# A selective-scan mixer: the injected term in PSUM, the readout on GpSimd with C broadcast by DMA

**Trace summary.** The page is one execution under the profiler, slowest core; times in us unless marked ns, Lnnn a source line. Parts: engine busy times, 40 slices in busy tenths (PEclk is TensorE's granted clock), DMA queues, the critical chain, the costliest instruction groups (busy, mean ns, idle before and its releaser), DMA issues.

```text
span 719.5 us, 6644 instructions
## 1 busy us (share of the span) xinstructions
PE 597.8 (83%) x1729; PEld 327.3 (45%) x1729; DVE 560.1 (78%) x629; ACT 339.4 (47%) x520; POOL 335.0 (47%) x170
## 2 busy tenths in 40 slices
PE   4999998888787876876999987887788668769996
PEld 3666644444433543433665543443354324436663
DVE  2352649999999999999536599999999999993111
ACT  3554676344645434333246843454654334324442
POOL 1042423465475753465633155744668445546022
PEclk9999999699988967889899988988888878889999
DMA  8600301000000003000003101000000030000400
GB/s 256 184 2 0 118 0 61 30 30 0 1 1 0 0 1 118 0 0 1 0 3 117 60 21 38 0 0 1 0 0 0 0 118 0 0 0 0 163 0 15
DMA packets 16188, 24.10 MB, mean 33 GB/s; under 512 B 2214, under 2 KB 10844, under 8 KB 16156
## 3 DMA queue, kind: packets, MB, share of 16 engines
q1 hardware_dynamic: 16156, 23.76, 10.0%
HBM read 22.58 MB, written 1.18 MB: 33 GB/s over the span
## 4 chain that ended last, share of the span: by engine, by line
DVE 32%; PE 22%; issue 8%; ACT 1%; DVEq 1%; POOLq 0%; POOL 0%; ACTq 0%
DVE state L819 19%; PE ye_ps L545 9%; PE z_ps L586 8%; DVE read L827 5%; DVE inject L777 4%; PE c_ps L602 2%; DVE y_part L709 1%; DVE dtu L811 1%; PE b_ps L602 1%; PE ms_ps L656 1%; PE ms_ps L619 0%; DVE u L799 0%; DVE xres L770 0%; DVE dt L807 0%; PE fs_ps L565 0%
## 5 line engine op out<-in xcount | busy, mean ns | idle before, releaser
L457 ACT ACTIVATE hid<-z_ps,vec_cols 128x512 f32<-128x512 f32 x256 | 174.2, 685 | 264.0 <-PE z_ps L586 262.8
L545 PE MATMUL ye_ps<-hid,w 128*128 128x512 f32 x512 | 283.9, 642 | 1.3 <-DVE y_sum L709 1.2
L403 POOL TENSOR_TENSOR y_ssm<-y_ssm,read 128x1024 f32<-128x1024 f32 x64 | 177.4, 2771 | 221.8 <-DVE read L827 221.8
L819 DVE TENSOR_TENSOR_SCAN state<-decay,inject 128x512 f32<-128x512 f32 x128 | 262.5, 2089 | 0.3
L586 PE MATMUL z_ps<-f_xhi,w_hi 128*128 128x512 f32 x256 | 177.3, 693 | 1.1 <-ACT f_xhi L434 1.1
L392 POOL TENSOR_TENSOR y_sum<-y_sum,y_part 128x512 f32<-128x512 f32 x56 | 96.1, 1716 | 114.3 <-DVE y_part L709 113.9
L545 PEld LDWEIGHTS ye_ps<-hid,w 128*128 128x128 f32 x512 | 105.6, 207 | 32.8 <-issue 6.1
L586 PE MATMUL z_ps<-f_xlo,w_hi 128*128 128x512 f32 x256 | 110.5, 432 | 2.6 <-DVE f_xlo L724 2.6
L586 PE MATMUL z_ps<-f_xhi,w_lo 128*128 128x512 f32 x256 | 110.1, 430 | 0.0
L467 ACT ACTIVATE decay<-dt,a_neg 128x512 f32<-128x512 f32 x128 | 85.0, 712 | 20.0 <-DVE state L819 17.9
L602 PE MATMUL b_ps<-bc,spread 64*128 64x512 f32 x64 | 35.5, 554 | 70.4 <-DVE inject L777 70.3
(11 more groups left out here) (97 smaller groups left out, 377.0 us busy)
## 6 DMA issues: line engine op xcount, KB each, us to landing
mask_bc<-mask_dram SPq DMA_DIRECT2D x32, 512.0 KB, 4.9
w<-in_L_ffn_W_dram SPq DMA_DIRECT2D x4, 512.0 KB, 6.9
xres<-in_L_attn_x_dram SPq DMA_DIRECT2D x4, 256.0 KB, 6.3
decay<-in_L_ffn_W_dram SPq DMA_DIRECT2D x4, 256.0 KB, 4.0
inject<-in_L_ffn_W_dram SPq DMA_DIRECT2D x4, 256.0 KB, 6.6
out_dram<-xres SPq DMA_DIRECT2D x4, 256.0 KB, 7.6
state<-in_L_attn_in_proj_w_dram SPq DMA_DIRECT2D x1, 256.0 KB
outp_sb<-n_L_attn_out_proj_w_dram SPq DMA_DIRECT2D x1, 128.0 KB
```

Of the source, the lines that this page charges most:

```text
L403: nc.gpsimd.tensor_tensor(y_ssm[:, :, :], y_ssm[:, :, :], read[:, st % 2, :, :], ALU.add)\
L457: nc.scalar.activation(hid[:, st % NHB, :], z_ps[st % 2][:, :], ACT.Relu, bias=vec_cols[:, st:st + 1]).then_inc(f_relu, 1)
L545: nc.tensor.matmul(ye_ps[e % 2][:, :], w2[:, e, ht, :], hid[:, i % NHB, :], start=(ht == 0), stop=(ht == HT - 1)).then_inc(f_down, 1)
L819: nc.vector.tensor_tensor_scan(state[:, st % 2, h, :], decay[:, st % 2, h, :], inject[:, st % 2, h, :], 0.0, ALU.mult, ALU.add).then_inc(m ...
```

**Old kernel.**

| what | value |
| --- | --- |
| median of 3 runs | 721.97 us (721.94 to 722.43) |
| span of the profiled execution | 719.5 us |
| TensorE matmul busy | 597.8 us (83%) |
| VectorE busy | 560.1 us (78%) |
| ScalarE busy | 339.4 us (47%) |
| GpSimd busy | 335.0 us (47%) |
| chain that ended last, by engine | VectorE 32%, TensorE 22%, issue 8% |
| mean share of the DMA engines | 10.0% of the span |

**Reference program.**

```python
proj = xb @ x_proj_w                       # xb: silu of a causal depthwise convolution
dt = softplus(proj[..., :DT_RANK] @ dt_proj_w + dt_proj_b)
b  = proj[..., DT_RANK:DT_RANK + D_STATE]
c  = proj[..., DT_RANK + D_STATE:]
a  = -exp(A_log)
def step(state, ts):
    u_t, dt_t, b_t, c_t = ts
    da  = exp(dt_t[:, :, None] * a)
    dbu = dt_t[:, :, None] * b_t[:, None, :] * u_t[:, :, None]
    state = da * state + dbu
    y_t = einsum('bds,bs->bd', state, c_t)
    return state, y_t
y = (ys + D_param * xb) * silu(z)
return y @ out_proj_w
```

**Patch.**

- TensorE no longer spreads C; its bank of PSUM now holds the injected term (`i_ps`, one half of the channels, one buffer), written and scanned by VectorE half by half.
- The rows of C are copied out of PSUM by ScalarE, written to DRAM, and broadcast to all partitions by DMA, four states at a time into two buffers (`c_bc`). For that, the rows of the projection are moved to partitions 0, 32 and 64.
- The product of state and C moves from VectorE to GpSimd, which does it for state n and then adds the product of state n - 1 to `y_ssm`.
- The loop of two iterations is written out in the program of every engine.

```diff
-        inject = sb("inject", [P, 2, NH, T])
+        ROW_B, ROW_C, ROW_DT = 0, 32, 64
+        XROWS = ROW_DT + R
+        c_rows = sb("c_rows", [ROW_C + S, T])
+        CHUNK = 4
+        c_bc = sb("c_bc", [P, 2, CHUNK, T])
+        c_dram = nc.dram_tensor("c_dram", (2, S, T), f32).ap()
-        c_ps = pb("c_ps")
+        i_ps = pb("i_ps")
...
-            with fori(0, 2) as k:
+            for k in range(2):
...
 # SyncE
+            def c_chunk(m, c):
+                if c >= 2:
+                    sp.wait_ge(m_read, S * m + CHUNK * (c - 1))
+                elif m > 0:
+                    sp.wait_ge(m_read, S * m - CHUNK * (1 - c))
+                sp.dma_start(c_bc[:, c % 2, :, :].rearrange("p s t -> p (s t)"),
+                             c_dram[m % 2, CHUNK * c:CHUNK * (c + 1), :].rearrange("s t -> (s t)").partition_broadcast(P))\
+                    .then_inc(c_in[c % 2], 16)
+            def step_m(st, m, h2, w):
+                if st == "xproj":
+                    sp.wait_ge(m_crow, m + 1)
+                    sp.dma_start(c_dram[m % 2], c_rows[ROW_C:, :]).then_inc(c_out, 16)
+                if st == "log":
+                    sp.wait_ge(c_out, 16 * m + 16)
+                    c_chunk(m, 0)
+                if st == "soft":
+                    c_chunk(m, 1)
+                if st in (5, 9):
+                    c_chunk(m, (st + 3) // 4)
...
 # GpSimd
+            def accumulate(m, st):
+                if st == 0:
+                    pool.wait_ge(m_skip, m + 1)
+                else:
+                    pool.wait_ge(m_sum, S * m + st)
+                pool.wait_ge(m_read, S * m + st + 1)
+                nc.gpsimd.tensor_tensor(y_ssm[:, :, :], y_ssm[:, :, :], read[:, st % 2, :, :], ALU.add).then_inc(m_sum, 1)
                 if isinstance(st, int):
-                    if st == 0:
-                        pool.wait_ge(m_skip, m + 1)
-                    else:
-                        pool.wait_ge(m_sum, S * m + st)
-                    pool.wait_ge(m_read, S * m + st + 1)
-                    nc.gpsimd.tensor_tensor(y_ssm[:, :, :], y_ssm[:, :, :], read[:, st % 2, :, :], ALU.add)\
-                        .then_inc(m_sum, 1)
+                    n = S * m + st
+                    pool.wait_ge(m_scan, NH * n + NH)
+                    pool.wait_ge(c_in[st // CHUNK % 2], 16 * (S // CHUNK // 2 * m + st // CHUNK // 2 + 1))
+                    if n >= 2:
+                        pool.wait_ge(m_sum, n - 1)
+                    c_row = c_bc[:, st // CHUNK % 2, st % CHUNK, :].unsqueeze(1).to_broadcast([P, NH, T])
+                    nc.gpsimd.tensor_tensor(read[:, st % 2, :, :], state[:, st % 2, :, :], c_row, ALU.mult).then_inc(m_read, 1)
+                    if st >= 1:
+                        accumulate(m, st - 1)
+                    if st == S - 1:
+                        accumulate(m, st)
...
 # ScalarE, step "xproj"
+                    if m > 0:
+                        act.wait_ge(c_out, 16 * m)
+                    nc.scalar.copy(c_rows[ROW_C:, :], ms_ps[ROW_C:ROW_C + S, :]).then_inc(m_crow, 1)
...
 # TensorE
-                if isinstance(st, int):
-                    if st >= 1 or h2 == 1:
-                        pe.wait_ge(m_read, S * m + st)
-                    spread_row(c_ps, S + st, h2).then_inc(m_C, 1)
                 if isinstance(st, tuple) and st[0] == "B":
-                    pe.wait_ge(m_inject, S * m + st[1])
+                    pe.wait_ge(m_inject, NH * (S * m + st[1]))
                     spread_row(b_ps, st[1], h2).then_inc(m_B, 1)
...
 # VectorE
-            def inject_step(m, s):
-                dve.wait_ge(m_B, S * m + s + 1)
-                nc.vector.tensor_tensor(inject[:, s % 2, :, :], dtu[:, :, :], halves(b_ps), ALU.mult).then_inc(m_inject, 1)
                 if isinstance(st, int):
                     n = S * m + st
-                    dve.wait_ge(m_inject, n + 1)
+                    dve.wait_ge(m_B, n + 1)
                     for h in range(NH):
+                        if NH * n + h:
+                            dve.wait_ge(m_scan, NH * n + h)
+                        nc.vector.tensor_tensor(i_ps[:, :], dtu[:, h, :], b_ps[:, :], ALU.mult).then_inc(m_inject, 1)
+                        dve.wait_ge(m_inject, NH * n + h + 1)
                         dve.wait_ge(m_decay, NH * n + h + 1)
+                        if n >= 2 and h == 0:
+                            dve.wait_ge(m_read, n - 1)
                         nc.vector.tensor_tensor_scan(state[:, st % 2, h, :], decay[:, st % 2, h, :],
-                                                     inject[:, st % 2, h, :], 0.0, ALU.mult, ALU.add).then_inc(m_scan, 1)
-                    if st + 1 < S:
-                        inject_step(m, st + 1)
-                    dve.wait_ge(m_scan, NH * n + NH)
-                    dve.wait_ge(m_C, n + 1)
-                    if st >= 2 or h2 == 1:
-                        dve.wait_ge(m_sum, S * m + st - 1)
-                    nc.vector.tensor_tensor(read[:, st % 2, :, :], state[:, st % 2, :, :], halves(c_ps), ALU.mult).then_inc(m_read, 1)
+                                                     i_ps[:, :], 0.0, ALU.mult, ALU.add).then_inc(m_scan, 1)
```

More of the change, by code:

```diff
@@ L66, in macaron_kernel @@
         convb_half = sb("convb_half", [P, NH])
-        xproj_sb = sb("xproj_sb", [P, NH, 2 * S + R])
-        dtw_sb = sb("dtw_sb", [2 * S + R, DI])
+        ROW_B, ROW_C, ROW_DT = 0, 32, 64
+        XROWS = ROW_DT + R
+        xproj_sb = sb("xproj_sb", [P, NH, XROWS])
+        dtw_sb = sb("dtw_sb", [XROWS, DI])
         alog_sb = sb("alog_sb", [P, NH, S])
@@ L75, in macaron_kernel @@
         outp_half = sb("outp_half", [P, NH, D])
-        spread = sb("spread", [4 * S, 2 * S, P], f32r)
+        spread = sb("spread", [4 * S, S, P], f32r)
         neg_half = sb("neg_half", [P, TT])
@@ L120, in macaron_kernel @@
         bc = sb("bc", [4 * S, 2, T], f32r)
-        dt_low = sb("dt_low", [2 * S + R, T])
+        dt_low = sb("dt_low", [XROWS, T])
+        c_rows = sb("c_rows", [ROW_C + S, T])
+        CHUNK = 4
+        c_bc = sb("c_bc", [P, 2, CHUNK, T])
         dt = sb("dt", [P, NH, T])
@@ L129, in macaron_kernel @@
         dt_lin, dt_abs = conv, conv_th
-        w1_stage = [buf[:, i, :, :].rearrange("p h t -> p (h t)")[:, j * H:(j + 1) * H]
-                    for buf in (decay, inject) for i in range(2) for j in range(NH * T // H)]
+        w1_stage = [decay[:, i, :, :].rearrange("p h t -> p (h t)")[:, j * H:(j + 1) * H]
+                    for i in range(2) for j in range(NH * T // H)]
+        w1_stage += [c_bc[:, 0, j, :] for j in range(4)]
         in_stage = state[:, 0, 0, 0:2 * DI]
         m_norm = conv[:, :, :].rearrange("p h (q d) -> p (h q) d", d=D)
+        c_dram = nc.dram_tensor("c_dram", (2, S, T), f32).ap()
         mask_dram = nc.dram_tensor("mask_dram", (3, E, T), f32).ap()
@@ L180, in macaron_kernel @@
         m_dtproj, m_soft, m_dt, m_dtu = sem("m_dtproj"), sem("m_soft"), sem("m_dt"), sem("m_dtu")
-        m_B, m_C, m_decay, m_inject = sem("m_B"), sem("m_C"), sem("m_decay"), sem("m_inject")
+        m_crow, c_out, c_in = sem("m_crow"), sem("c_out"), [sem("c_in0"), sem("c_in1")]
+        x_pad = sem("x_pad")
+        m_B, m_decay, m_inject = sem("m_B"), sem("m_decay"), sem("m_inject")
         m_scan, m_read, m_sum = sem("m_scan"), sem("m_read"), sem("m_sum")
@@ L279, in macaron_kernel, with run @@
         assert last_side(FIRST)[0] == last_side(LOOP)[0]
-        def run(step_f, step_m, fori):
+        def run(step_f, step_m):
             for i, (_, st, n) in enumerate(FIRST):
@@ L337, in _ @@
             xpv = x_proj_w.rearrange("(h p) r -> p h r", p=P)
-            sp.dma_start(xproj_sb[:, :, 0:2 * S], xpv[:, :, R:R + 2 * S]).then_inc(ld_mix, 16)
-            sp.dma_start(xproj_sb[:, :, 2 * S:], xpv[:, :, 0:R]).then_inc(ld_mix, 16)
-            sp.dma_start(dtw_sb[2 * S:, :], dt_proj_w).then_inc(ld_mix, 16)
+            sp.wait_ge(x_pad, 1)
+            for row, col, width in ((ROW_B, R, S), (ROW_C, R + S, S), (ROW_DT, 0, R)):
+                sp.dma_start(xproj_sb[:, :, row:row + width], xpv[:, :, col:col + width]).then_inc(ld_mix, 16)
+            sp.dma_start(dtw_sb[ROW_DT:, :], dt_proj_w).then_inc(ld_mix, 16)
             sp.dma_start(alog_sb[:, :, :], A_log.rearrange("(h p) s -> p h s", p=P)).then_inc(ld_mix, 16)
@@ L357, in step_f @@
                         .then_inc(mask_in[c], 16)
-            run(step_f, lambda *_: None, sp.Fori)
+            def c_chunk(m, c):
[17 more added lines that the diff above has]
+                    c_chunk(m, (st + 3) // 4)
+            run(step_f, step_m)
             for b in range(B):
@@ L371, in _ @@
             pool.wait_ge(const_set, 2)
+            nc.gpsimd.memset(xproj_sb[:, :, :], 0.0).then_inc(x_pad, 1)
             def normalise(src, mv, var, rstd, norm, ln, power, normed, n):
@@ L411, in step_m @@
                     nc.gpsimd.tensor_tensor(y_ssm[:, :, :], y_ssm[:, :, :], zg[:, h2], ALU.mult).then_inc(m_y, 1)
```

(66 more changed lines are left out.)

**Forecast.** VectorE set the pace at 6.6 us a state; after the change GpSimd would, at 4.7. The gain's ceiling was 1.8 us a state, 118 us over 64 states; keeping about half gave 658 us, range 618 to 695.

**Outcome.** The edit hardly moved the run time (+0.42%).

The changed kernel takes 725.12 us (median of 4 runs, 724.34 to 726.78) against 722.04 us before. The ratio is 1.0042, with a 95% interval of 1.0027 to 1.0056: it is slower by 0.4%, where 658 us was forecast. The profiled execution has a span of 723.0 us.

The account below looks back on a forecast made before the run.

Parts of the forecast that it names:

- The scan joins the operations that do not suffer beside GpSimd: VectorE's scans in each state: with inject in PSUM, about 1.16 us each instead of 2.09 on average.
- Half injects of 0.65 us: VectorE, per state: two half injects of some 0.65 us, half of 1.19 plus a fixed part, an estimate.
- GpSimd operations of 2.37 us: GpSimd, per state: a product and a sum of 2.37 us, 4.7 us in all.
- The pace passes to GpSimd: In the states: GpSimd at 4.7 us a state sets the pace, VectorE needing 3.6 us plus short waits.
- about half of the ceiling of 118 us is kept: Over 64 states: gain at most 1.8 us a state, 118 us, of which about half should remain.
- GpSimd's backlog reaches TensorE through the epilogues: At the epilogues: GpSimd's backlog delays TensorE, one reason for keeping only half the gain; no separate size given.
- C's broadcast is loaded a chunk ahead and hides: DMA broadcast of C: loaded a chunk ahead, it should hide; no cost was put on it.
- Unrolling is worth little: The loop of two iterations written out: worth little; no size given in the prediction.
- The way to a slower kernel, a scan that still contends: Scan from PSUM still contends: GpSimd pays 3.29 us twice, 6.6 us a state, about 760 us; chance of slower 0.07.

**Why the prediction was wrong.**

The main cause of the outcome is an order of steps that the change left alone. TensorE spreads B's row for the next state just before the step of this state, and there it waits until VectorE has used the old row. In the changed kernel that use ends only with the third of the four operations of this state's step. TensorE stands still for it, 127 us in all against 70 us before, and VectorE then waits for TensorE's expert products, 88 us against 64. With the spread moved behind the state's step, and nothing else, these waits were 39 and 68 us, and the changed kernel took 670.66 us instead of 725.12. A late DMA is the second cause: with the second chunk of C's rows issued some 40 us earlier (alone), it took 710.83 us. With both edits it took 654.68 us.

- **The scan joins the operations that do not suffer beside GpSimd, at 1.16 us: right.** It measured 1.22 us, against 2.09 before. With inject put back in SBUF, the rest of the work divided as in the change and the second chunk of C issued early, it measured 2.48 us and the kernel took 748.86. The Trainium skill states the rule in "SBUF — State Buffer", section "Who interferes with whom": a VectorE instruction with two inputs in SBUF contends with a GpSimd instruction that reads SBUF; one with at most one such input, outside the two-port performance modes, does not. The trace agrees: 2.48 us with `decay` and `inject` both in SBUF, 1.22 us with `inject` in PSUM.
- **Half injects of 0.65 us and GpSimd operations of 2.37 us: right.** They measured 0.69, 2.36 and 2.42 us.
- **The pace passes to GpSimd, and about half of the ceiling of 118 us is kept: the step that failed.** It added up busy time per engine, allowed VectorE some short waits, put TensorE's wait for VectorE at nothing, and let the three engines run side by side as freely as the sum allows. In the stretch from 500 to 560 us no engine was busy over 45 of 60 us. GpSimd stood idle 121 us before its products, so it did not set the pace. The profile before had the clue: TensorE already waited 70 us for inject and 27 us for the read product, at two fixed places in its program. With the spread moved and the chunk of C issued early, the pace did pass to GpSimd for long runs of states: it was busy 56 of 60 us in that stretch (48 were forecast), with 4.87 us from product to product, and the kernel took 654.68 us. That this lies near 658 us is in part luck: "about half" was a guess that no sum of the prediction worked out.
- **GpSimd's backlog reaches TensorE through the epilogues: hardly in the changed kernel, but right once the larger wait was gone.** Before and after the change TensorE waited 2.2 us for the experts' sum; for the gate product with which GpSimd ends a mixer it waited 0.9 us before and 14.0 after. With the spread of B's row moved, these two waits were 26.4 and 31.1 us.
- **C's broadcast is loaded a chunk ahead and hides: wrong.** The transfer itself is short (4.6 us in the median from issue to landing, for 1 MB), but its issue stood behind a mask load in SyncE's queue until 141.79 us, and GpSimd waited about 13 us for it in each iteration. Issued early, it made the kernel 14.3 us faster.
- **Unrolling is worth little: right.** The kernel before with only its loop written out took 723.62 us, 1.0015 of before (1.0005 to 1.0025): about 1 us more.
- **The way to a slower kernel, a scan that still contends: not what happened.** The kernel became slower with the scan at 1.22 us. The price of 760 us for a scan that contends was near: with inject back in SBUF it was 748.86 us, where GpSimd's product and sum took 2.44 and 3.07 us and not 3.29 each.

What stays open is whether TensorE's wait hurts because inject lost its lead of a state, or because the row comes free so late within a state that has become short. The old kernel without the lead (inject made at the start of its own state, the loop written out) took 718.59 us, 3.5 us less than before, although TensorE's wait for inject rose from 70 to 109 us. There the row came free after the first operation of the step, and the scans became cheaper at the same time (2.09 to 1.68 us), so that run does not settle it. Nor does the changed kernel with inject back in SBUF and a state ahead: TensorE's wait was 118.6 us, but there the long scans kept VectorE busy 558.5 us. No run gave the injected term a second buffer in PSUM, and none moved the spread in the old kernel.

**What to carry to other kernels.**

Shorter operations gained this kernel nothing while two engines waited for each other in turn. Before summing what a change takes off the busiest engine, look for each place where another engine's program waits for that one, and ask at which operation of a step the wait will now be released and what stands behind it. When a change moves an operation or splits it, check in the same edit where the steps that wait for it stand. A load that is early enough in the list can still be late in its queue, when an issue ahead of it in the same queue waits for a buffer.

**What the runs showed of the hardware.**

In the changed kernel TensorE paid for its long waits a second time. In the trace after it waited 4.73 us until 268.04 us. The stretches before and after that wait (busy us of the engines, then the granted clock):

```profile
258.90:262.00 3.10, 3.08 (x12) 1.95 (x13) 1.22 (x1) 1.05 (x2) 1.80 (x1) 1.00 0.00 0
...
268.00:272.00 4.00, 3.96 (x13) 3.24 (x14) 1.91 (x3) 1.55 (x3) 2.68 (x2) 0.50 0.00 0
272.00:276.00 4.00, 1.40 (x3) 0.58 (x3) 3.89 (x10) 2.46 (x5) 3.22 (x2) 0.50 0.72 264
276.00:280.00 4.00, 2.09 (x4) 1.45 (x5) 3.83 (x7) 0.00 (x0) 0.81 (x1) 0.50 0.00 0
```

The granted clock was 1.00 (2.4 GHz) before the wait and 0.50 (1.2 GHz) in the 12 us behind it, and a spread of B's row took 0.79 us (at 268.04 us) instead of 0.49 (at 258.92 us). The ten longest waits at this place in that trace, of 4.5 to 7.0 us, were each followed by a spread of 0.74 to 0.79 us; not every wait was, since behind 1.88 us (until 252.66 us) it took 0.50. Over the whole run, 1665 matmuls kept TensorE busy 561.9 us in the changed kernel and 543.3 us with both edits, at a mean clock of 0.886 and 0.912.
